# Products of zeros on TensorE in the waits of a router

## The diff under test

TensorE gets extra products of a tile of ones with a tile of zeros (bfloat16, 128 x 128 by 128 x 512), which write zeros into bank 3 of PSUM and signal nobody: 14 ahead of the wait for the router's weights, one ahead of each tile of logits from the third on (6 in all), and 16 ahead of the wait for the picks. The bank is written again by the rank's products before it is read.

```diff
                 @block.tensor
                 def _(pe):
+                    def zeros(n):
+
+                        for _ in range(n):
+                            pe.matmul(PS[:, 3, :], onesb[:], zerob[:], start=True, stop=True)
+
+                    zeros(14)
                     pe.wait_ge(s_w, 48)
                     for t in range(NT):
                         if t >= 2:
+                            zeros(1)
                             pe.wait_ge(s_logm, t - 1)
                         for k in range(KD):
                             mm = pe.matmul(PS[:, t % 2, 0:X0], xT[:, k, t * P:(t + 1) * P], wg[:, k, :],
...
                         mm.then_inc(s_log, 1)
 
                     vectors.products(pe, V_FIRST, V_AHEAD)
+                    zeros(16)
                     pe.wait_ge(s_pick, 1)
```

## What the kernel has to compute

```python
def _L0_ffn_ref(x, Wg, bg, W1, b1, W2, b2, gamma, beta):      # x: (1, 1024, 512), 64 experts, K = 2
    probs = jax.nn.softmax(x @ Wg + bg, axis=-1)
    topk_vals, topk_idx = jax.lax.top_k(probs, K)
    sparse_w = jnp.sum(jax.nn.one_hot(topk_idx, E, dtype=probs.dtype) * topk_vals[..., None], axis=-2)
    h = jax.nn.relu(jnp.einsum('bsd,edh->bseh', x, W1) + b1)
    expert_out = jnp.einsum('bseh,ehd->bsed', h, W2) + b2
    out = jnp.einsum('bse,bsed->bsd', sparse_w, expert_out) + x
    ...                                                        # layer norm, gamma, beta
```

## Where the time went without the edit

| What | Value |
|---|---|
| time, median of 3 runs | 1160.85 us (1159.94 to 1162.55) |
| profiled execution: own time / span | 1166.88 us / 1165.2 us |
| mean granted TensorE clock, whole span | 0.914 |
| TensorE busy, whole span | 984.4 us (84%) |
| transposes of the layer norm end; routing's first load is issued | about 256.5; 257.42 us |
| logits on TensorE | 261.45 to 275.37 us |
| GpSimd issues the first scatter | 293.88 us |
| product of the slot table on TensorE | 303.53 us, after 4.88 us of idle time |
| last copy of the routing block (ScalarE) ends | 322.05 us |
| first transpose of the experts' block | 329.26 us |

### One profiled run, no edit

The page is one execution under the profiler, slowest core; times in us unless marked ns, Lnnn a source line. Parts: engine busy times, 40 slices in busy tenths (PEclk is TensorE's granted clock), DMA queues, the critical chain, the costliest instruction groups (busy, mean ns, idle before and its releaser), DMA issues. The chain is left out here.

```text
span 1165.2 us, 16494 instructions
## 1 busy us (share of the span) xinstructions
PE 984.4 (84%) x5310; PEld 651.4 (56%) x5310; DVE 738.5 (63%) x1680; ACT 512.4 (44%) x694; POOL 565.5 (49%) x446
## 2 busy tenths in 40 slices
PE   2999899979669988885498798888899899968897
PEld 1444578768635444442255588887774354434565
DVE  6888659545412222221794989995477899887764
ACT  3233554342111111111132578889637878856332
POOL 1000275600546433321301688999478888873252
PEclk9999899965579999997598899999989999999999
DMA  3000000305659999991501011311012111372350
GB/s 122 1 0 1 0 1 7 139 26 193 218 172 401 406 407 408 400 379 62 200 19 38 1 56 37 92 56 37 1 49 73 37 55 37 103 231 96 124 190 35
DMA packets 72152, 143.01 MB, mean 123 GB/s; under 512 B 25120, under 2 KB 38152, under 8 KB 71952
## 3 DMA queue, kind: packets, MB, share of 16 engines
q1 hardware_dynamic: 61360, 121.07, 29.4%
q0 software_dynamic: 10720, 21.01, 5.2%
HBM read 136.08 MB, written 20.11 MB: 134 GB/s over the span
## 5 line engine op out<-in xcount | busy, mean ns | idle before, releaser
L2280 POOL TENSOR_TENSOR am<-CT,qb 128x1024 f32<-128x1024 f32 x128 | 301.1, 2386 | 36.7 <-DMA qb<-q_scratch 17.2
L2407 DVE TENSOR_TENSOR am<-PS,am 128x1024 f32<-128x1024 f32 x128 | 156.4, 1222 | 35.7 <-ACT PS L2302 29.7
L2302 ACT ACTIVATE PS<-adb,ab 128x1024 f32<-128x1024 f32 x128 | 143.0, 1117 | 63.4 <-DVE am L2407 62.2
L2401 DVE CUSTOM_DVE_ANT_0 masked<-PS,mask 128x1024 f32<-128x1024 f32 x128 | 156.1, 1220 | 22.2 <-issue 20.2
L2500 PE MATMUL PS<-h,PT 128*128 128x129 f32 x1024 | 127.7, 282 | 22.2 <-ACT PT L2309 12.3
L2309 ACT ACTIVATE PT<-am,as 128x1024 f32<-128x1024 f32 x128 | 145.3, 1135 | 0.3 <-DVE am L2407 0.3
L2513 PE MATMUL PS<-PT,h 128*65 128x512 f32 x256 | 122.8, 615 | 21.1 <-ACT a_oT L2316 15.1
L2500 PEld LDWEIGHTS PS<-h,PT 128*128 128x128 f32 x1024 | 121.0, 196 | 30.0 <-issue 18.3
L1167 DVE COPY yo<-PS 128x512 f32<-128x512 f32 x36 | 24.9, 692 | 146.3 <-PE PS L1132 146.3
L1058 POOL DMA_INDIRECT ys_scratch<-yo,r_rowsi x36 | 36.6, 1018 | 117.2 <-PE PS L1102 83.6
L1115 PE MATMUL PS<-w1r,xgT 128*64 128x256 f32 x576 | 71.8, 392 | 19.9 <-DMA w1r<-in_L_ffn_W 19.9
(11 more groups left out here) (442 smaller groups left out, 1787.9 us busy)
## 6 DMA issues: line engine op xcount, KB each, us to landing
w1r<-in_L_ffn_W SPq DMA_DIRECT2D x28, 1024.0 KB
w2r<-in_L_ffn_W SPq DMA_DIRECT2D x28, 1024.0 KB
w2r<-in_L_ffn_W SPq DMA_DIRECT2D x16, 512.0 KB
w1r<-in_L_ffn_W SPq DMA_DIRECT2D x16, 512.0 KB
adb<-a_scratch SPq DMA_DIRECT2D x16, 512.0 KB, 4.0
qb<-q_scratch SPq DMA_DIRECT2D x14, 512.0 KB, 4.1
wc<-in_L_gnn_W SPq DMA_DIRECT2D x4, 1024.0 KB, 9.4
w1x<-in_L_ffn_W SPq DMA_DIRECT2D x2, 2048.0 KB, 10.9
```

The costliest lines, as they stand in the source:

```text
L2280: pool.tensor_tensor(am[:, k % RING, :], CT[:, s, :], qb[:, hd % 2, :], ALU.add).then_inc(s_sum, 1)
L2302: act.activation(RELU, adb[:, hd % 2, :], ACT.Relu, bias=ab[:, s, hd:hd + 1]).then_inc(s_relu, 1)
L2401: dve.tensor_tensor_reduce(masked[:], wide(row_bank(hd)), mask[:, t, :], 1.0, -3.0e38, ALU.subtract, ALU.max, mrow[:, hd % 2, t:t + 1]).th ...
L2407: dve.tensor_tensor(am[:, k % RING, :], RELU, am[:, k % RING, :], ALU.add).then_inc(s_all, 1)
```

## Timing with the edit

Run time stayed within half a per cent, down by 0.49%.

| | before | after |
|---|---|---|
| time, median of 20 runs each | 1162.1 us (1158.92 to 1165.23) | 1156.21 us (1152.57 to 1160.56) |
| ratio, 95% interval | | 0.9951 (0.9939 to 0.9962) |
| span of the profiled execution | 1165.2 us | 1154.3 us |
| mean granted TensorE clock, profiled execution | 0.914 | 0.928 |

The ratio is a gain of 5.7 us, between 4.4 and 7.1. Two executions of about 2500 us at a granted clock of 1.00, one of the kernel before and one of the kernel without the 14 zeros further down, are a slower state and are left out of all ratios.

A forecast was written before the change was run, and what follows sets the result against it. Routing was taken as a serial stretch, its logits bound by TensorE at half clock. Gains of 4.6 us in the logits and 1.1 us in the rank sum to 5.7 us, giving 1155.2 us, range 1150.5 to 1161.5.

The forecast's parts named there:

- the sum: Routing's two gains added: 4.6 us in the logits and 1.1 us in the rank, 5.7 us in all.
- The clock was already back when routing began and was lost in TensorE's 4.92 us wait for the router's loads.: Start of routing: layer norm's transposes restored full clock for about 3.3 of 5 us; the 4.92 us load wait lost it.
- Fourteen zeros take 3.0 us and end before the weights land.: Wait for router's weights: 14 zeros at about 0.21 us, ending at 260.5 us before weights at 261.45, cost nothing.
- The logits with their six zeros take 9.3 us, since load-heavy products gain less than the clock's ratio.: Routing's logits: about 8 us plus 1.3 us for six zeros, 9.3 against 13.9, a gain of 4.6 us.
- VectorE's pick of the experts keeps its length.: Routing, after the logits: VectorE's pick stays as long as before, so no gain or loss there.
- The 16 zeros fit into the wait for the picked experts, and the 45 small products of the rank become 1.1 us shorter.: Ahead of picks: 3.4 us of zeros fit the 2.90 us wait plus attention products' saving; rank loses about 1.1 us.
- Everything behind moves forward unchanged.: Behind the rank: VectorE's chain, then TensorE at half clock, moves forward unchanged; the experts keep the lead.
- The other side: logits with one zero a tile are too thin and the clock falls anyway.: Routing's logits: clock falls, zeros cost 2.6 us there and 3.9 us ahead of the pick, 1167.4 us; slower given 0.12.

## Looking back

### Why the prediction was right, and which of its terms was mis-sized

The forecast was 1155.2 us, a gain of 5.7; measured were 1156.21 us and a gain of 5.7 (4.4 to 7.1). That the gain agrees to a tenth is luck: the traces have 6.7 us up to the end of the rank's products, 1 us more than the sum, and the time of whole kernels shows 1 us less than the traces. The main cause is the one it named: routing's logits are bound by TensorE, and 14 products of zeros in the wait for the router's loads keep the granted clock at full (1.00 through the wait and the logits, where it fell to 0.50 in the wait before), so that the eight tiles of logits take 8.3 us in place of 13.9. Three runs show it from both sides. With those 14 alone the kernel took 1155.33 us, ratio 0.995, all of the gain that the times resolve; with everything but those 14 it took 1164.64 us, ratio 1.0027, with logits of 15.8 us; with all 36 products at their places but 64 columns wide in place of 512, 1161.95 us, ratio 0.9996.

Point by point:

- *The clock was already back when routing began and was lost in TensorE's 4.92 us wait for the router's loads.* Right. In the kernel before it reads 1.00 from 255.0 to 258.3 us and 0.50 from 258.5 us on, with TensorE idle from 256.5 to 261.45. This agrees with the Trainium skill, "TensorE: Matmul & The Clock Gate", section "What's actually happening": "the default state is throttled, and activity releases the throttle." The logits qualify its second half: TensorE was busy all through their 13.9 us, and the clock stayed at half.
- *Fourteen zeros take 3.0 us and end before the weights land.* Right: they take 3.2 us to the end of the last, end about 0.8 us ahead, and the logits start 4.02 us after the first load was issued, 4.03 before. But their price of 0.21 us each came out by luck: it was read from 24 instructions counted in a window of 5 us, of which two had begun before it, and those float32 products start 0.227 us apart in the trace. The zeros start 0.215 us apart.
- *The logits with their six zeros take 9.3 us, since load-heavy products gain less than the clock's ratio.* This term was mis-sized: they took 8.3 us (262.92 to 271.24). A tile went from 1.7 to 0.84 us, the full factor of two; with the six zeros' 1.3 us taken off, the logits alone took 7.0 us and not 8, and the discount of 1 us for weight loads was unfounded.
- *VectorE's pick of the experts keeps its length.* Right: 8.1 us from the end of the logits to the mask of the picked experts in both.
- *The 16 zeros fit into the wait for the picked experts, and the 45 small products of the rank become 1.1 us shorter.* Right: 1.06 us of idle time is left, and from the first of the 45 to VectorE's copy behind them it is 1.6 us, 2.7 before. With only the 16 left out that copy came 1.07 us later. But the term is conditional: in the profile of a kernel without the six, where the clock had been lost in the logits, the 16 ended late and cost 0.5 us.
- *Everything behind moves forward unchanged.* Right where it was counted: VectorE's chain from that copy to the places of the tokens has the same length to 0.01 us, and the experts' block ends 7.2 us earlier. One reason given was inexact: the experts' weight stream does not start with their first products; its first loads are issued in routing, from 259.6 us on in the kernel before, and only the later ones follow the products (the next at 336.06 us, after the change at 328.57). By the traces the sum up to the rank is 6.7 us; the missing 1 us in the times is within their interval. It cannot be isolated: the time of an execution less its stretch up to that copy ranges from 1130.7 to 1138.1 us over the eight profiled executions, and does not go with the length of the stretch.
- *The other side: logits with one zero a tile are too thin and the clock falls anyway.* It did not happen with the six wide zeros in either profile that had them and the 14. Without them it did in two of the three profiles (clock lost about 2.5 us into the logits, which then took 11.6 and 11.8 us), and the times of those two kernels spread wider, with a standard deviation of 4.3 us against 2.5 for the change.

That last point is what the prediction did not see: it counted the six as needed company of the logits at a price of 1.3 us. In the median they neither gain nor lose (1155.33 and 1155.08 us without them, 1156.21 with all 36). The likely reading is that an execution that holds the clock without them is faster and one that loses it slower, so that they buy a narrower spread. This is argued, not shown: the profiles of the two kernels with the wide spread show only executions that lost the clock, losing it costs 4.6 to 5.1 us up to the copy behind the rank, while their times range over 12 and 14 us, and the kernel without the 14, whose profile has no full clock to lose in the logits, spreads by 3.7 us too.

What decides in an execution without the six wide ones was not settled. By half-microsecond windows the clock had risen 3.7 to 3.8 us before routing's first load was issued in the two profiles that lost it, and 2.7 us before in the one that held it with six narrow products (2.4 and 2.7 in the two with wide ones, which held it); no run varied this by itself.

### What to carry to other kernels

Where the granted clock is at full ahead of a wait and at half behind it, and the stage behind is bound by TensorE, fill the wait itself with wide products that end just before it does: here 3.0 us of them in a 4 us wait gave about 5.8 us by themselves, and 0.6 us of narrow ones gave nothing. How few would do was not tried. Take the clock's full factor of two for the stage behind, also where the weight loads are as busy as the products, as in these logits (a tile went from 1.7 to 0.84 us). Judge such a change by many executions, as one profile may show an unusual one (two profiles here were off their kernels' medians by 4.8 and 8.4 us), and read in the profile whether the clock was held: the mean clock of an execution does not tell (0.926 in one that lost it in the logits).

### What the runs showed of the hardware

- The logits (float32, 64 columns wide, TensorE busy throughout by the profile) did not raise the clock from half in 13.9 us before, nor in 15.8 us with a wide zero a tile from the third on. The closest pair has the same logits with the same six narrow products: begun at half clock they stayed at 0.50 for 14.6 us, begun at full clock they stayed at 1.00 for 7.7 us. Keeping looks easier than raising, by one profile of each; two profiles without the six lost a full clock after 2.4 and 2.5 us.
- Sixteen wide products back to back raised it on their way, in 5.0 and 5.3 us, where 16 at the 0.43 us of half clock would have been 6.8.
- A zero product of 512 columns starts 0.215 us after the last one at full clock (14 in 3.18 us, 0.38 of it the last one) and 0.43 us at half. The Trainium skill, "TensorE: Matmul & The Clock Gate", section "Wait — 56ns, not 53.3ns?", states 215.7 and 426.7 ns for this width; the traces agree.
